# Storing each normalised graph in two halves instead of one

## The diff under test

GpSimd scales four row tiles, issues the DMA that stores these four, scales the other four and issues a second DMA. Each half raises `s_out` and `s_stored`, so the counts waited for change; `x_res` is still reported free only when both halves have landed. `KC` is 4, `KT` is 8, `B` is 8 and `DMA` is 16, what one DMA adds to its semaphore.

```diff
@@ -431,13 +431,13 @@
             turns(sp, turn)
 
             for c in range(CHUNKS):
-                sp.wait_ge(s_out, B)
+                sp.wait_ge(s_out, 2 * (B - 1) + 1)
                 if c == 1:
                     sp.wait_ge(s_end_out, 1)
                 for h in range(2 - c):
                     sp.dma_start(last_rows(out, c, h), last_tiles(c, h)).then_inc(s_end_stored, DMA)
             sp.wait_ge(s_end_stored, DMA * 2 * CHUNKS)
-            sp.wait_ge(s_stored, DMA * (B - 1))
+            sp.wait_ge(s_stored, 2 * DMA * (B - 1))
 
 
         @block.gpsimd
@@ -463,14 +463,17 @@
             def normalise_and_store(n):
                 rows(n, slice(0, KT))
                 pool.wait_ge(s_shift, n + 1)
-                for k in range(KT):
-                    row = nc.gpsimd.tensor_scalar(x_res[:, k, :], x_res[:, k, :], rstd[:, k:k + 1], shift[:, k:k + 1],
-                                                  ALU.mult, ALU.add)
-                row.then_inc(s_out, 1)
-                pool.wait_ge(s_out, n + 1)
-                pool.dma_start(out[n, :, :].rearrange("(k p) d -> p k d", p=P), x_res[:]).then_inc(s_stored, DMA)
+                out_n = out[n, :, :].rearrange("(k p) d -> p k d", p=P)
+                for half_ in range(2):
+                    for k in range(half_ * KC, (half_ + 1) * KC):
+                        row = nc.gpsimd.tensor_scalar(x_res[:, k, :], x_res[:, k, :], rstd[:, k:k + 1],
+                                                      shift[:, k:k + 1], ALU.mult, ALU.add)
+                    row.then_inc(s_out, 1)
+                    pool.wait_ge(s_out, 2 * n + half_ + 1)
+                    ks = slice(half_ * KC, (half_ + 1) * KC)
+                    pool.dma_start(out_n[:, ks], x_res[:, ks]).then_inc(s_stored, DMA)
                 if n < B - 2:
-                    pool.wait_ge(s_stored, DMA * (n + 1))
+                    pool.wait_ge(s_stored, 2 * DMA * (n + 1))
                     nc.gpsimd.memset(large_home[:], 0.0).then_inc(s_res_free, 1)
 
             for n in range(B - 1):
```

## What the kernel has to compute

```python
h = x                                            # (8, 1024, 256)
for _ in range(3):
    a = einsum('nm,bmd->bnd', adj, h)
    av = concatenate([a, a], -1)
    z = sigmoid(lin(av, w3) + lin(h, u3))
    r = sigmoid(lin(av, w4) + lin(h, u3))
    hv = tanh(lin(av, w5) + lin(r * h, u5))
    h = (1 - z) * h + z * hv
out = layernorm(x + h)                           # over the 256 features, no weights
```

## Baseline

| What | Value |
|---|---|
| Time, median of 3 (lowest to highest) | 1156.34 us (1155.36 to 1157.14) |
| The profiled execution's own time; its span | 1157.18 us; 1155.4 us |
| TensorE matmul busy | 1134.5 us (98%) |
| VectorE, ScalarE, GpSimd busy | 777.5, 504.9, 73.0 us (67, 44, 6%) |
| Granted TensorE clock | 0.9 or more of full speed in 39 of 40 slices |
| Chain that ended last: TensorE; store of `x_res`; GpSimd | 88%; 3%; 2% of the span |
| Stores of `x_res`: count, size, issue to landing | 7, 1024 KB, median 10.1 us |

### One profiled run, no edit

One profiled execution on the slowest core, in us unless ns is written; L12 is line 12 of the kernel. 1 busy time (PEld: TensorE's weight loads), 2 busy tenths in 40 slices (PEclk: granted clock), 3 DMA queues, 4 the chain that ended last, 5 costly groups with the idle time before them and its releaser, 6 DMA issues.

```text
span 1155.4 us, 14016 instructions
## 1 busy us (share of the span) xinstructions
PE 1134.5 (98%) x5145; PEld 943.1 (82%) x5145; DVE 777.5 (67%) x1026; ACT 504.9 (44%) x807; POOL 73.0 (6%) x100
## 2 busy tenths in 40 slices
PE   9999999999999999999999999999999999999995
PEld 8988888888887888888877888888887888888884
DVE  6984755657777566575787655755777747556576
ACT  6654444444444444444434444444443444444432
POOL 1000000000303000000032000000020300000004
PEclk9999999999999999999999999999999999999998
DMA  9543524416746243263654732623456645144142
GB/s 295 200 120 115 182 67 116 115 68 187 241 155 200 94 144 110 73 183 95 196 166 131 251 110 73 182 72 111 128 167 196 220 128 182 61 123 111 72 146 74
DMA packets 95116, 163.44 MB, mean 141 GB/s; under 512 B 9542, under 2 KB 27472, under 8 KB 95056
## 3 DMA queue, kind: packets, MB, share of 16 engines
q1 hardware_dynamic: 92720, 154.96, 43.7%
q0 software_dynamic: 2064, 7.35, 1.7%
q10 hardware_dynamic: 272, 0.26, 0.1%
HBM read 117.45 MB, written 12.58 MB: 113 GB/s over the span
## 4 chain that ended last, share of the span: by engine, by line
PE 88%; DVE 4%; DMA 3%; POOL 2%; issue 1%; ACT 1%; SPq 0%; POOLq 0%; DVEq 0%; ACTq 0%
PE slot L494 45%; PE slot L504 32%; PE slot L660 9%; DMA out_dram<-x_res 3%; PE slot L528 2%; POOL x_res L467 2%; DMA h_nodes<-in_adj_dram 1%; DVE node_tiles L954 1%; DVE x_res L975 1%; DVE agg L954 0%; POOL rstd L458 0%; PE slot L544 0%; DVE x_in L957 0%; ACT agg L712 0%; DVE rbuf L1035 0%
## 5 line engine op out<-in xcount | busy, mean ns | idle before, releaser
L504 PE MATMUL slot<-adj_ops,node_tiles 128*128 128x512 f32 x1380 | 320.7, 389 | 2.8 <-ACT rbuf L803 2.4
L504 PEld LDWEIGHTS slot<-adj_ops,node_tiles 128*128 128x128 f32 x1380 | 258.8, 188 | 57.7 <-issue 3.2
L954 DVE TENSOR_TENSOR agg<-rbuf,agg 128x512 fp32r<-128x512 f32 x92 | 59.5, 688 | 131.4 <-ACT agg L712 131.3
L504 PE MATMUL slot<-adj_sums,node_tiles 128*128 128x512 f32 x552 | 128.9, 389 | 0.0
L494 PE MATMUL slot<-agg,w4T_hi 128*128 128x512 f32 x384 | 126.3, 390 | 2.2 <-DVE agg L954 2.2
L494 PE MATMUL slot<-node_tiles,u3T_hi 128*128 128x512 f32 x384 | 126.0, 389 | 0.0
L494 PE MATMUL slot<-agg,w5T_hi 128*128 128x512 f32 x384 | 126.0, 389 | 0.0
L494 PE MATMUL slot<-agg,dzT_hi 128*128 128x512 f32 x384 | 126.0, 389 | 0.0
L504 PEld LDWEIGHTS slot<-adj_sums,node_tiles 128*128 128x128 f32 x552 | 103.6, 188 | 21.5
L660 PE MATMUL slot<-agg,u5T_hi 128*128 128x512 f32 x368 | 117.0, 389 | 0.0
L1223 DVE TENSOR_TENSOR rbuf<-rbuf,hT 128x1024 f32<-128x1024 f32 x48 | 58.7, 1224 | 75.5 <-ACT rbuf L782 75.3
(11 more groups left out here) (122 smaller groups left out, 1607.6 us busy)
## 6 DMA issues: line engine op xcount, KB each, us to landing
adj_ops<-saved_A SPq DMA_DIRECT2D x45, 2048.0 KB, 10.2
h_nodes<-rbuf SPq DMA_DIRECT2D x368, 64.0 KB, 5.3
x_in<-in_x_dram SPq DMA_DIRECT2D x7, 1024.0 KB, 10.7
hT<-x_res SPq DMA_DIRECT2D x112, 64.0 KB, 2.0
x_res<-in_x_dram SPq DMA_DIRECT2D x7, 1024.0 KB, 5.7
out_dram<-x_res POOLq DMA_DIRECT2D x7, 1024.0 KB, 10.1
saved_A<-adj_ops SPq DMA_DIRECT2D x2, 2048.0 KB, 14.7
weight_rows<-in_L_gnn_w_w_dram SPq DMA_DIRECT2D x3, 512.0 KB, 11.9
```

The source lines that it names most:

```text
L504: last = nc.tensor.matmul(ps, node[:, low, cols], mov[:, k, :], start=not adds and k == n == 0, stop=k == KC - 1 and n == 2, skip_group_ch ...
L954: return nc.vector.tensor_tensor(dst, src, hi.bitcast(F32), ALU.subtract)
```

## On the chip

Change in run time: +0.3%.

The changed kernel takes 1159.47 us, median of 9 runs (1158.26 to 1162.19); the kernel before took 1156.37 us beside it (9 runs, 1155.36 to 1158.0). The ratio is 1.003, with a 95% interval of 1.0021 to 1.0039. The profiled execution of after is one of its quicker ones (1158.85 us) and that of before one of its slower ones (1157.18 us), so the two traces are only 1.6 us apart in span (1157.0 against 1155.4 us).

The account below looks back on a forecast made before the run. TensorE was taken to bound the kernel (matmuls fill 1134.5 of 1155.4 us); closing three gaps returns about 2.2 us, with nothing counted for the earlier residual load or the ending: predicted 1154.2 us, range 1152.6 to 1156.4.

Parts of the forecast that it names:

- Only these three gaps of TensorE matter, and they hang on the store.: TensorE waits for VectorE's low part (line 954) three times, 2.2 us in all; all three were taken as store-caused.
- Half the bytes land in 3 to 6 us, so the second half lands 2 to 5 us earlier than the whole store did.: Second half's store, issued near 309.8 us, lands between 313 and 316 us; the whole store landed at about 318.3 us.
- The last issue comes 1.3 us later.: On GpSimd, the second half is issued near 309.8 us, 1.3 us later than the whole store was.
- At the end GpSimd's slack covers the added 1.3 us.: At the end GpSimd's last use waits 2.13 us for VectorE, covering added issue and wait of 1.3 us; nothing gained.
- The stated way to the other side: Shared queues land the second half 1 to 2 us later; gaps grow 3 to 6 us, about 1160 us; slower 0.07.

## Review

### Why the prediction was wrong

The prediction had the second half land early enough to close three gaps of TensorE, and 2.2 us return; the kernel became 3.1 us slower. The main cause of the 3.1 us: an issue in the middle of the row tiles makes the last piece's issue 2.5 us later, and half the bytes bring the landing only about 1.8 us nearer to that issue, so x_res does not come free earlier but on average 0.7 us later. This falls on three places, one for each pair of graphs but the last (first, third and fifth graph), where VectorE waits for x_res and TensorE then stands still for a low part from VectorE. With only the first six graphs in halves the kernel was 2.3 us slower (1.3 to 3.4 by its interval); the remaining 0.8 us are put down to the ending, where the runs are less sure.

The traces agree. From the start of GpSimd's first instruction for the graph to the free x_res these three turns took 18.9 us on average (18.3 to 19.2) in the three traces in which these graphs' stores are issued behind all eight row tiles, and 19.6 us (18.9 to 20.0) in the three with halves. TensorE's three gaps together were 2.2, 1.6 and 1.7 us in the former, 3.2, 4.3 and 4.1 us in the latter: 2.0 us more on average, which lies within the interval of the 2.3 us.

- *Only these three gaps of TensorE matter, and they hang on the store.* Right. With all eight row tiles scaled but only four of them stored, the store landed 2.1 us earlier, the gaps were gone and the kernel was 2.8 us faster.
- *Half the bytes land in 3 to 6 us, so the second half lands 2 to 5 us earlier than the whole store did.* This is the step that failed. A half took 7.9 us (median of fourteen), a whole store 10.1 us (median of seven), and x_res was free 6.7 to 7.5 us after the issue of a single row tile. By the records of the packets the first packet of a store starts 4.4 to 4.7 us after the issue for the six whole stores that run beside the reload of the adjacency (2 MB) and the exchange (64 KB copies between tiles), and 4.1 to 5.0 us for the halves in the three turns; for the whole store at the end, with the other queue idle, it starts after 1.5 us. Only the time behind the first packet shrinks with the size: the data packets took 4.3 to 5.5 us for these six whole stores, and 2.5 to 3.5 us where one DMA carried half the bytes. I took the shortest whole store, 5.1 us, as a bound; that is the undisturbed one of the seventh graph. The Trainium skill, "DMA: Bandwidth & Descriptors", section "Anatomy of one DMA — SWDGE (gpsimd) path", has the same form: a fixed part of about 2.0 us, mostly behind the last byte, and a part that goes with the bytes. The trace agrees on the form, not on the size and place of the fixed part: beside other transfers it was near 6 us by estimate (twice 8.0 less 10.1, the medians for half and for all the bytes), most of it ahead of the first packet, and there the measurement decides.
- *The last issue comes 1.3 us later.* It came 2.5 us later: 1.2 us for the first issue and its wait, and 1.3 us because the row tiles took 7.51 us (3.15 and 4.36 us) in place of 6.25 us. In the trace single row tiles last from 0.55 to 2.04 us, and the long ones lie beside VectorE operations that read two operands from SBUF. The Trainium skill, "SBUF — State Buffer", section "Who interferes with whom", says that a VectorE instruction with two SBUF inputs contends with a GpSimd instruction that reads SBUF, and that the port pair they share is an exclusive lock. The trace agrees: where GpSimd waited for VectorE's subtraction at the end, four row tiles took 2.17 us instead of 3.14 us.
- *At the end GpSimd's slack covers the added 1.3 us.* The slack did cover it (GpSimd still waited 2.29 us for VectorE), but the delay moved GpSimd's last row tiles onto VectorE's subtraction into hT, which is on the path. It took 1.98 us instead of 1.23 us, and TensorE's last transposes came after 3.31 us without a matmul instead of 2.56 us. They ran at a granted clock of 0.50 (1.2 GHz of 2.4), four of them in 1.11 us, where before it was 1.00 and four took 0.66 us. That this clock is owed to the change is not shown: with the first six graphs in pieces of seven and one row tiles and the seventh whole, the transposes came after 2.55 us and four took 1.11 us too. From GpSimd's first instruction for the seventh graph to the end it was 26.5 us with that graph in halves, against 25.5 to 25.8 us in the traces without this overlap. By the times, the seventh graph alone in halves cost 0.5 us, with an interval from 0.2 us faster to 1.9 us slower, so this part is less sure than that of the first six graphs.
- *The stated way to the other side* (the halves share the queues with other transfers, the second half lands 1 to 2 us later than the whole store did, the three gaps grow by as much, to about 1160 us) has the right direction. x_res was free 0.7 us later on average, because the last issue came later and the fixed part of the landing did not shrink; a second DMA to share the queues cost nothing where both were issued behind all row tiles (ratio 1.0, 0.9991 to 1.0008). That its time is close to the measured 1159.47 us is in part luck: the gaps grew less than it says, and the ending, which it left out, adds to them.

With the first six graphs stored in pieces of seven and one row tiles there is the same added issue, but the last piece lands early enough: the kernel is 1.6 us faster than before (0.7 to 2.8). The split was wrong in its place, not in kind.

### What to carry to other kernels

Splitting a store helps only if the last piece lands earlier: add what the extra issue and the interrupted work put ahead of the last issue, and subtract only that part of the landing time that shrinks with the bytes, read from stores of the same queue in the same stretch, not from one that ran alone. Where a fixed part dominates, try a small last piece and a large first one: here eight row tiles cut into seven and one gained 1.6 us, cut into four and four for the same graphs lost 2.3 us. When work on a helper engine moves by a microsecond, look at which operation on the critical engine it will now run beside; slack on the helper says nothing about that.

### What the runs showed of the hardware that was not expected

- GpSimd row tiles and VectorE operations with two SBUF operands hold each other up in either direction: a row tile of 0.55 us lasted up to 2.04 us, and a VectorE subtraction of 1.23 us lasted 1.98 us.
- From issue to first packet a store of GpSimd's queue that did not follow another within 4 us took 1.4 to 1.6 us with the other queue idle, and 4.1 to 5.2 us beside the reload of the adjacency and the exchange, for 512 KB, 896 KB and 1 MB alike. Beside these transfers a second half issued 0.8 us behind the first started 5.7 to 6.0 us after its own issue, and a single row tile issued 3.1 us behind the other seven after 4.9 to 5.5 us, counting the packets in their order.
